# A graph layer and expert layer on one core: longer loop bodies in the edge stage, a smaller gate bias load, and blocks that end without a GpSimd drain

## The chip, the cores and the metric

The kernel runs on one core of one Trainium2 chip. The metric is the device time of one execution in microseconds. The engines are named as in the profile: PE (TensorE, the matmuls) with PEld (its weight loads), DVE (VectorE), ACT (ScalarE), POOL (GpSimd) and SP (SyncE); a "q" behind a name means the engine's sequencer, which also issues its transfers.

## The reference

There are 12500 nodes of 256 numbers and 200000 edges, sorted by their target node. In short:

```python
h = layernorm(x) @ Wn.T + bn
e = edge_attr @ We.T + be
a = leaky_relu(sum((h[src] + e) * attn))         # one score per edge
a = exp(a - segment_max(a, dst)[dst])
a = a / (segment_sum(a, dst)[dst] + 1e-16)
x = x + relu(segment_sum(h[src] * a, dst))
t = layernorm(x)
expert = argmax(softmax(t @ gate_w + gate_b)); prb = its probability
y = relu(t @ w1[expert] + b1) @ w2[expert] + b2  # 8 experts, 1954 places each
x = x + nan_to_num(y * prb, kept places only)
```

## The kernel before

The program is four blocks that follow each other. At the end of a block all five engines meet: each drains itself, the others report to POOL, and POOL then releases all of them.

`prepare` normalises the nodes, writes one row of 258 numbers per node to DRAM and makes tables for the edges. `edges` walks over 1660 steps (1563 tiles of 128 edges, and 97 more where a tile belongs to two node tiles), in 104 chunks of 16. For each step POOL gathers 128 node rows by an indirect DMA (L619), ACT makes a weighted one-hot matrix of the targets (`dist` L938, `onehot` L949), PE multiplies the two (`sums` L1019) and DVE adds the result to its node tile in SBUF (`node_sums`, L867 for the first step of a chunk and L870 for the others). Beside the steps of chunk c, DVE works out the scores of chunk c + 1 and the products of the edges of chunk c + 2 (L718): the scores begin with `raw_score` (L755), which waits until all 16 gathers of chunk c + 1 have landed (`gathered[i]`). Before each chunk DVE reads 32 registers from SBUF (L885), which say where the steps' sums lie. POOL has three chunk buffers; it may fill one again as soon as PE has used it (L617). The last chunk has 12 real steps; before the change POOL gathers 16 for it.

The order on each engine is the order of the code. The loop over the chunks is written by `in_threes`, since buffers and semaphores go round in threes: a few chunks are written out at either end and the others stand in a loop whose body holds three chunks. The loops are DVE's (chunks 3 to 92), ACT's and PE's (3 to 101), POOL's and SP's. Towards the end, SP queues three loads for the next block behind its last chunk tables: `gate_x_first`, `gate_w` and `gate_b` (L697 to L699).

`route` adds the sums to the nodes, normalises them, finds each node's expert and its place there, in 15 batches of 7 node tiles or fewer. DVE counts with `choose` and `give_slots`; POOL scatters the rows of a batch to DRAM (L1368) once DVE has the places (`slot_of`, L1273). `carry` holds the counts that go from one batch to the next. POOL then waits until its scatters have landed, and the block ends (L1068).

`experts` runs through 8 experts with 4 blocks of 492 places each. SP loads the rows (L1476 to L1479), DVE normalises them (L1658), PE turns them (L1497) and multiplies with three-part weights (L1524, L1540), and POOL scatters the result to the output (L1753).

Of the kernel before, what the change touches and what calls it, by code (L numbers as in the profile page):

```python
# [25 lines left out]
F32R = mybir.dt.float32r  # L26
ALU = mybir.AluOpType
# [4 lines left out]
P = 128  # L32
BIG = 1e30
CHUNK_STEPS = 16
# [5 lines left out]
def ceil_div(a, b):  # L40
    return -(-a // b)


class Sizes:


    def __init__(self, x, src, edge_attr, w1):
        self.nodes, self.dim = x.shape
        self.edges = src.shape[1]
        self.edge_dim = edge_attr.shape[1]  # L50
        self.experts, _, self.hidden = w1.shape
# [8 lines left out]
        assert self.last_edges < P and self.chunks > self.dot_chunks > 6  # L60
        self.step_blocks = ceil_div(self.chunks * CHUNK_STEPS, P)
# [21 lines left out]
def prepare(nc, z, x, src, dst, Wn, bn, We, be, attn, T, D):  # L83
# [5 lines left out]
    B, K, KW, U, W, NT = z.step_blocks, z.table, z.k1, z.turn, z.row, z.node_tiles  # L89
    XB, RB, HR, TR, SB = 4, 3, 4, 2, 3  # L90
# [4 lines left out]
    with ExitStack() as ctx:  # L95
        sb = lambda name, shape, dt=F32: ctx.enter_context(nc.sbuf_tensor(name, shape, dt))
# [18 lines left out]
        rows = sb("rows", [P, B, 2, P])  # L115
# [18 lines left out]
        psH = [ps(f"node_psH{i}") for i in range(HR)]  # L134
# [17 lines left out]
                                "xc_turned", "xcT_ready", "h_ready", "row_ready"))  # L152
        block = ctx.enter_context(nc.Block())

# [365 lines left out]
def early(c, k):  # L520

    return isinstance(c, int) and c < k


def in_threes(engine, start, end, group):


    numbered = lambda a, b: [(c % 3, c // 3, c) for c in range(a, b)]
    a, b = min(end, 3 * ceil_div(start, 3)), max(start, 3 * (end // 3))
    if start < a:  # L530
        group(numbered(start, a))
    if b - a > 3:
        with engine.Fori(a // 3, b // 3) as n:
            group([(i, n, 3 * n + i) for i in range(3)])
    elif a < b:
        group(numbered(a, b))
    if max(a, b) < end:
        group(numbered(max(a, b), end))


def edges(nc, z, edge_attr, x, gate_w, gate_b, T, D, acc):
# [5 lines left out]
    C, G, W, DC = z.chunks, CHUNK_STEPS, z.row, z.dot_chunks  # L547
    S = z.dim + 1
    RING = 4
    H = G // 2  # L550
    LEAD = z.node_tiles
    with ExitStack() as ctx:
# [50 lines left out]
        no_max = sb("no_max", [1, 1])  # L603
        block = ctx.enter_context(nc.Block())

        @block.gpsimd
        def _(pool):
            def group(chunks):
                for i, n, c in chunks:
                    of = lambda g: T["first_src"][:, c * G + g:c * G + g + 1] if early(c, 3) else idx[i][:, g:g + 1]  # L610
                    if not early(c, 3):
                        pool.wait_ge(idx_loaded[i], 16 * n)
                    for g in range(G):
                        if g % 4 == 0:
                            if not early(c, 3):

                                pool.wait_ge(step_summed, (c - 3) * G + g + 4)  # L617
                            pool.sem_inc(z.passed, 1)
                        pool.indirect_dma_start(rows[i][:, g, 0:W], None, D["table"][:, :],  # L619
                                                bass.IndirectOffsetOnAxis(of(g), 0)).then_inc(gathered[i], 16)  # L620

            in_threes(pool, 0, 3, group)
            in_threes(pool, 3, C, group)

        @block.sync
        def _(sp):
# [56 lines left out]
            def without_edges(chunks):  # L683
# [14 lines left out]
            sp.dma_start(T["gate_w"][:], gate_w.rearrange("(k p) e -> p k e", p=P)).then_inc(gate_loaded, 16)  # L698
            sp.dma_start(T["gate_b"][:], gate_b.rearrange("(a b e) -> a b e", a=1, b=1).to_broadcast([P, 2 * z.turn, z.experts]))\  # L699
              .then_inc(gate_loaded, 16)  # L700
# [4 lines left out]
        def _(v):  # L705
# [22 lines left out]
            def score_steps(i, n, c, columns, ahead):  # L728
# [19 lines left out]
                def raw_scores():  # L748
                    if ahead:
                        keep_dots(ahead[2])  # L750
                    v.wait_ge(gathered[i], 16 * G * (n + 1))
                    v.wait_ge(aligned_ready, c + 1)
                    if not first:
                        v.wait_ge(score_ready, c)
                    nc.vector.tensor_tensor(raw[:], rows[i][:, :, W - 1], aligned[:], ALU.add).then_inc(raw_ready, 1)  # L755

# [150 lines left out]
            in_threes(v, 0, 3, group)  # L907
            in_threes(v, 3, DC - 3, group)
            in_threes(v, DC - 3, DC - 2, group)
# [5 lines left out]
        def _(act):  # L915
# [57 lines left out]
            in_threes(act, 0, 3, group)  # L973
            in_threes(act, 3, C - 1, group)
            in_threes(act, C - 1, C, lambda chunks: group(chunks, last=True))

        @block.tensor
        def _(pe):
# [35 lines left out]
            def tile(i, c, g):  # L1014

                pe.wait_ge(onehot_ready, c * G + g + 1)
                if not (early(c, 1) and g < RING):
                    pe.wait_ge(step_added, c * G + g - RING + 1)
                nc.tensor.matmul(sums[g % RING][:, 0:S], onehot[:, g % RING, :], rows[i][:, g, 0:S],  # L1019
                                 start=True, stop=True).then_inc(step_summed, 1)  # L1020
# [34 lines left out]
def route(nc, z, x, gate_w, gate_b, w1, b1, w2, b2, T, D, acc, out, F):  # L1055
# [12 lines left out]
    with ExitStack() as ctx:  # L1068
# [19 lines left out]
        hot_all, cum_all = (sb(n, [P, E * (2 * U + 1)], BF16) for n in ("hot", "hot_sums"))  # L1088
        carry = sb("carry", [P, E])
        picked, place, over, slot_f = sb("picked", [P, E, 2 * U]), sb("place", [P, 2 * U]), sb("over", [P, 2 * U]), sb("slot_f", [P, 2 * U])  # L1090
# [13 lines left out]
        chain = sem("route_chain")  # L1104
        block = ctx.enter_context(nc.Block())
        end = lambda b: firsts[b] + sizes[b]
# [93 lines left out]
        def _(v):  # L1200
            done = [0]

            def link(instruction):
                done[0] += 1
                instruction.then_inc(chain, 1)
                v.wait_ge(chain, done[0])
# [22 lines left out]
            def choose(b):  # L1229
# [10 lines left out]
                                             wide(row[:, 0:k, RSTD]), ALU.mult))  # L1240
                nc.vector.tensor_tensor(lg, lg, gb[:, 0:k, :], ALU.add).then_inc(lg_ready, 1)
                v.wait_ge(lg_ready, b + 1)
# [41 lines left out]
            for e in range(E):  # L1284
                nc.vector.memset(share[:, :, e:e + 1], e / E)
            link(nc.vector.memset(carry[:], 0.0))
            v.wait_ge(w_summed, 1)
# [87 lines left out]
def experts(nc, z, w1, b1, w2, b2, T, D, out, F):  # L1375
# [5 lines left out]
    E, NB, K1, K2, TB, PR = z.experts, z.blocks, z.k1, z.k2, 4, z.slot_tile  # L1381
    HR, RAW, M, R = 4, 3, 2, z.slot_row
    WEIGHT, MEAN, RSTD, ID = range(z.dim, R)
    turns = E // 2
    with ExitStack() as ctx:
# [29 lines left out]
            sem("y_turned"), sem("y_scaled"))  # L1415
        block = ctx.enter_context(nc.Block())

# [71 lines left out]
        def _(pe):  # L1489
# [23 lines left out]
            def one(m, i, b, first, last):  # L1513
# [22 lines left out]
                for k in range(K2):  # L1536
                    pe.wait_ge(hT_ready, blk * K2 + k + 1)
                    for n in range(M):
# [223 lines left out]
def gnn_moe(nc, x, src, dst, edge_attr, Wn, bn, We, be, attn, gate_w, gate_b, w1, b1, w2, b2, out):  # L1762
    z = Sizes(x, src, edge_attr, w1)
    with ExitStack() as ctx:
# [24 lines left out]
        with ExitStack() as sums:  # L1789
            with ExitStack() as gnn:  # L1790
# [11 lines left out]
                    "gate_w": right("gate_weights", [P, z.k1, z.experts]),  # L1802
                    "gate_b": right("gate_bias", [P, 2 * z.turn, z.experts]),
                }
# [30 lines left out]
```

## Time and profile before

| | |
|---|---|
| Median of 3 runs | 3239.71 us (3236.94 to 3240.38) |
| The profiled execution | 3239.16 us, span 3237.4 us |
| `prepare` | 0 to 168 us |
| `edges` | 168 to 2297 us |
| `route` | 2297 to 2466 us |
| `experts` | 2466 to 3237 us |
| PE / DVE / ACT / POOL busy, whole span | 78 / 65 / 59 / 59% |

The span runs from the first to the last instruction. Busy shares are means over four stages with different limits, so they don't say which engine sets the end of one of them; that is read from the waits in each stage.

### The profile page before, as it was taken

What the parts mean: (1) busy time and instruction counts of PE and PEld (TensorE: products, weight loads), DVE (VectorE), ACT (ScalarE), POOL (GpSimd) and SP (SyncE); (2) the same over time, 40 slices, a digit from 0 to 9 for tenths busy, and PEclk for the clock granted to TensorE, in tenths of its full rate; (3) what the DMA queues carried; (4) which work ended last, traced back from release to release, by engine and by line L of the source; (5) the groups of instructions that cost most, each with busy time, mean ns of one, the idle gap of its engine ahead of it and who ended that gap; (6) DMA issues with size and microseconds to landing.
All of it is one profiled execution on the core that took longest, in us unless ns stands there. A gap on an engine that the chain in (4) does not pass through costs nothing. (4 is left out here: it accounts for less than half of the span.)

```text
span 3237.4 us, 56761 instructions
## 1 busy us (share of the span) xinstructions
PE 2529.6 (78%) x9025; PEld 1725.8 (53%) x9025; DVE 2112.1 (65%) x9709; ACT 1912.2 (59%) x4950; POOL 1912.8 (59%) x1951
## 2 busy tenths in 40 slices
PE   6937777777777777777777677775895999999997
PEld 5724444434344434434444343442684888888886
DVE  6766666666666666666666666674794666666665
ACT  3646566566666566566566566675883555555554
POOL 4077777777777777777777777777272222222222
PEclk8967666677766677677666767777656999999999
DMA  6666666566666666666555555544484212222210
GB/s 196 198 191 172 171 171 171 162 181 171 171 168 171 168 171 171 172 171 175 150 158 158 157 158 159 159 123 119 144 270 115 61 49 52 71 59 69 73 32 15
DMA packets 439742, 459.05 MB, mean 142 GB/s; under 512 B 88524, under 2 KB 370179, under 8 KB 439487
## 3 DMA queue, kind: packets, MB, share of 16 engines
q0 software_dynamic: 109776, 244.14, 27.8%
q1 hardware_dynamic: 302731, 186.22, 20.2%
q10 hardware_dynamic: 26980, 26.23, 2.6%
q14 instruction: 209, 1.71, 0.2%
q8 instruction: 46, 0.75, 0.1%
HBM read 388.31 MB, written 76.38 MB: 144 GB/s over the span
## 5 line engine op out<-in xcount | busy, mean ns | idle before, releaser
L619 POOL DMA_INDIRECT gathered<-node_rows,chunk_src x1616 | 1546.7, 957 | 492.3 <-issue 440.8
L1019 PE MATMUL sums<-gathered,onehot 128*128 128x257 f32 x3328 | 1439.0, 563 | 455.7 <-DVE node_sums L870 205.3
L1019 PEld LDWEIGHTS sums<-gathered,onehot 128*128 128x128 f32 x3328 | 779.4, 268 | 930.4 <-issue 397.1
L949 ACT ACTIVATE onehot<-dist,prob,neg_prob 128x128 f32<-128x128 f32 x1664 | 805.8, 484 | 508.2 <-PE sums L1019 501.6
L870 DVE TENSOR_TENSOR node_sums<-sums,node_sums 128x257 f32 x1560 | 648.7, 416 | 71.1 <-DVE node_sums L870 33.9
L938 ACT ACTIVATE dist<-iota,neg_pos 128x128 f32<-128x128 f32 x1664 | 643.8, 387 | 8.2 <-issue 8.1
L1753 POOL DMA_INDIRECT out<-slot_out,slot_rows x128 | 182.7, 1428 | 595.8 <-DVE slot_out L1683 363.9
L718 DVE CUSTOM_DVE_ANT_0 edge_rows<-edge_rows,we_attn 128x128 f32<-128x128 f32 x1568 | 433.2, 281 | 6.6 <-DMA edge_rows<-in_edge_attr 6.6
L1630 DVE TENSOR_TENSOR h_low<-h_raw,h_high 128x492 fp32r<-128x492 f32 x256 | 169.9, 669 | 262.6 <-ACT h_high L1592 262.4
L867 DVE SCALAR_TENSOR_TENSOR node_sums<-node_sums,factor,sums 128x257 f32 x104 | 50.2, 483 | 414.4 <-PE sums L1019 231.0
L1589 ACT ACTIVATE h_raw<-exp_psH,b1s 128x492 f32<-128x492 f32 x256 | 174.0, 680 | 102.5 <-PE exp_psH L1524 92.7
L742 DVE COPY aligned_dots<-dots 128x1 f32 x1664 | 233.2, 145 | 0.2
L1524 PE MATMUL exp_psH<-x_high,w_high 128*128 128x492 f32 x512 | 200.1, 391 | 5.2 <-issue 3.2
L1540 PE MATMUL exp_psY<-h_high,w_high 128*128 128x492 f32 x512 | 199.9, 390 | 0.0
L1524 PE MATMUL exp_psH<-x_high,w_low 128*128 128x492 f32 x512 | 198.0, 387 | 0.0
L1524 PE MATMUL exp_psH<-x_low,w_high 128*128 128x492 f32 x512 | 197.9, 387 | 0.0
L1540 PE MATMUL exp_psY<-h_high,w_low 128*128 128x492 f32 x512 | 197.1, 385 | 0.0
L1540 PE MATMUL exp_psY<-h_low,w_high 128*128 128x492 f32 x512 | 197.0, 385 | 0.0
L920 ACT ACTIVATE expd<-centred 16x128 f32<-16x128 f32 x104 | 32.1, 308 | 271.1 <-DVE centred L840 271.1
L1592 ACT ACTIVATE h_high<-exp_psH,b1s 128x492 fp32r<-128x492 f32 x256 | 173.5, 678 | 0.0
L1558 ACT ACTIVATE slot_yT<-exp_psY,b2s 128x492 f32<-128x492 f32 x64 | 42.9, 672 | 187.2 <-PE exp_psY L1540 187.2
L1368 POOL DMA_INDIRECT expert_rows<-slot_row,slot_of x98 | 99.3, 1013 | 56.5 <-issue 25.3
(230 smaller groups left out, 3132.3 us busy)
## 6 DMA issues: line engine op xcount, KB each, us to landing
edge_rows<-in_edge_attr SPq DMA_DIRECT2D x195, 512.0 KB
gathered<-node_rows,chunk_src POOLq DMA_INDIRECT x1616
w_raw<-in_L_ffn_w SPq DMA_DIRECT2D x16, 1024.0 KB, 9.4
expert_rows<-zeros SPq DMA_DIRECT2D x64, 249.8 KB
slot_rows<-expert_rows SPq DMA_DIRECT2D x31, 499.7 KB
node_rows<-node_row ACTq DMA_DIRECT2D x13, 903.0 KB, 7.9
node_x<-in_x ACTq DMA_DIRECT2D x13, 896.0 KB, 7.0
out<-slot_row SPq DMA_DIRECT2D x13, 896.0 KB, 5.2
```

Source lines behind the costliest of these rows:

```text
L619: pool.indirect_dma_start(rows[i][:, g, 0:W], None, D["table"][:, :], bass.IndirectOffsetOnAxis(of(g), 0)).then_inc(gathered[i], 16)
L718: op = nc.vector.tensor_tensor_reduce(out=ea[r][:, g % H, :], in0=ea[r][:, g % H, :], in1=T["we"][:], scale=1.0, scalar=0.0, op0=ALU.mult, ...
L742: op = nc.vector.tensor_copy(aligned[:, g:g + 1], dots[:, ds(columns[g], 1)])
L870: nc.vector.tensor_tensor(at, sums[g % RING][:, 0:S], at, ALU.add).then_inc(step_added, 1)
L938: nc.scalar.activation(dist[:, g % RING, :], T["iota"][:], ACT.Abs, bias=T["neg_pos"][:, ds(c * G + g, 1)])\
L949: nc.scalar.activation(onehot[:, g % RING, :], dist[:, g % RING, :], ACT.Relu, scale=neg_prob[i][:, g:g + 1], bias=prob[i][:, g:g + 1]).th ...
L1019: nc.tensor.matmul(sums[g % RING][:, 0:S], onehot[:, g % RING, :], rows[i][:, g, 0:S], start=True, stop=True).then_inc(step_summed, 1)
L1524: op = nc.tensor.matmul(psH[f % HR][:, 0:z.block], w[:, k, f * P:(f + 1) * P].bitcast(F32R), xT[:, k, :].bitcast(F32R), start=(k == 0 and ...
L1540: op = nc.tensor.matmul(psY[n][:, 0:z.block], w[:, k, n * P:(n + 1) * P].bitcast(F32R), h[:, k, :].bitcast(F32R), start=(k == 0 and part = ...
L1589: nc.scalar.activation(h_raw[:, f % RAW, :], psH[f % HR][:, 0:z.block], ACT.Relu, bias=b1s[i][:, f:f + 1])\
L1592: nc.scalar.activation(h_high[:, f, :].bitcast(F32R), psH[f % HR][:, 0:z.block], ACT.Relu, bias=b1s[i][:, f:f + 1]).then_inc(relu_ready, 1)
L1753: pool.indirect_dma_start(out[:, :], bass.IndirectOffsetOnAxis(xs[b][:, t, ID:ID + 1].bitcast(I32), 0), total[b % 2][:, t, :], None, bound ...
```

## The change

It has six parts. (1) `in_threes` takes a factor k, and the loops of DVE, ACT and PE in the edge stage are written with k = 4: their bodies hold 12 chunks. DVE's loop then covers chunks 12 to 83 in 6 turns (before: 30 turns of 3), ACT's and PE's 12 to 95 in 7 turns (before: 33); what lies outside is written out. POOL's and SP's loops are as before. (2) POOL gathers 12 steps for the last chunk, and PE and DVE read the twelfth where they read the later ones. (3) The gate bias is loaded once per partition (8 numbers) and spread by the add that reads it; before, each partition got 14 copies. (4) POOL is no longer drained at the end of a block. (5) `carry` is gone; the counts go from the old sums straight to the next batch's column. (6) PE does 20 matmuls at the start of `experts`, on weights that are there already, into PSUM that is written over later.

```diff
-def in_threes(engine, start, end, group):
+def in_threes(engine, start, end, group, k=1):
...
-    if b - a > 3:
-        with engine.Fori(a // 3, b // 3) as n:
-            group([(i, n, 3 * n + i) for i in range(3)])
+    if b - a > 3 * k:
+        with engine.Fori(a // (3 * k), b // (3 * k)) as n:
+            group([(i % 3, n * k + i // 3, 3 * k * n + i) for i in range(3 * k)])
...
-        block = ctx.enter_context(nc.Block())
+        block = ctx.enter_context(nc.Block(no_gpsimd_drain=True))
...
+                    real = z.steps - c * G if isinstance(c, int) and c == C - 1 else G
-                    for g in range(G):
+                    for g in range(real):
...
-            sp.dma_start(T["gate_b"][:], gate_b.rearrange("(a b e) -> a b e", a=1, b=1).to_broadcast([P, 2 * z.turn, z.experts]))\
+            sp.dma_start(T["gate_b"][:], gate_b.rearrange("(a e) -> a e", a=1).to_broadcast([P, z.experts]))\
...
-                    v.wait_ge(gathered[i], 16 * G * (n + 1))
+                    v.wait_ge(gathered[i], 16 * G * n + 16 * real)
...
-            in_threes(v, 3, DC - 3, group)
+            in_threes(v, 3, DC - 3, group, 4)
...
-            in_threes(act, 3, C - 1, group)
+            in_threes(act, 3, C - 1, group, 4)
...
-            in_threes(pe, 3, C - 1, group)
+            in_threes(pe, 3, C - 1, group, 4)
...
-                nc.vector.tensor_copy(hot[:, :, 0], carry[:])
+                if b > 0:
+                    before = sizes[b - 1]
+                    nc.vector.tensor_copy(hot[:, :, 0], hots(before)[1][:, :, before])
...
-                link(nc.vector.tensor_copy(carry[:], cum[:, :, k]))
...
+            for n in range(WARM):
+                nc.tensor.matmul(psH[n % HR][:, 0:z.block], F["w1_high"][:, 0, 0:P].bitcast(F32R),
+                                 F["w1_low"][:, 0, 0:z.block].bitcast(F32R), start=True, stop=True)
```

Three places show what moved; lines after the change are up to 9 higher. The first is POOL's order at the end of the edge stage, before:

```order
41 L533 REGISTER_ALU
42 L533 COMPARE_AND_BRANCH
43 L619 DMA gathered<-node_rows,chunk_src 128x258 x32
44 L552 UNCONDITIONAL_BRANCH
45 L1357 UNCONDITIONAL_BRANCH
46 L1363 IOTA slot_row 128x7
```

and after:

```order
41 L534 REGISTER_ALU
42 L534 COMPARE_AND_BRANCH
43 L621 DMA gathered<-node_rows,chunk_src 128x258 x28
44 L553 UNCONDITIONAL_BRANCH
45 L1366 UNCONDITIONAL_BRANCH
46 L1372 IOTA slot_row 128x7
```

Behind POOL's loop 28 gathers stand where 32 stood. The second place is DVE's scoring of the last chunk, between two of its adds, before:

```order
2026 L870 ISA
2027 L870 TENSOR_TENSOR node_sums<-sums,node_sums 128x257
2028 L755 TENSOR_TENSOR raw_score<-gathered,aligned_dots 128x16
2029 L761 SCALAR_TENSOR_TENSOR score<-raw_score 128x16
2030 L870 ISA
```

and after:

```order
5297 L878 TENSOR_TENSOR node_sums<-sums,node_sums 128x257
5298 L759 TENSOR_TENSOR raw_score<-gathered,aligned_dots 128x12
5299 L761 TENSOR_TENSOR raw_score<-gathered,aligned_dots 128x4
5300 L769 SCALAR_TENSOR_TENSOR score<-raw_score 128x16
5301 L878 ISA
```

One more small DVE instruction stands in the last scoring; it copies the twelfth step's score term to the four places behind it. The third place is PE's order where `experts` begins, before:

```order
585 L1068 UNCONDITIONAL_BRANCH
586 L1488 UNCONDITIONAL_BRANCH
587 L1497 MATMUL exp_psT<-ident,slot_xn 128x123 x8
588 L1524 MATMUL exp_psH<-x_high,w_high 128x492
589 L1524 MATMUL exp_psH<-x_low,w_high 128x492
```

and after:

```order
1113 L1077 UNCONDITIONAL_BRANCH
1114 L1497 UNCONDITIONAL_BRANCH
1115 L1556 MATMUL exp_psH<-w_low,w_high 128x492 x20
1116 L1506 MATMUL exp_psT<-ident,slot_xn 128x123 x8
1117 L1533 MATMUL exp_psH<-x_high,w_high 128x492
```

The 20 matmuls stand ahead of the first turning of rows.

## Rows read from the trace of the kernel before

**Rows 1.** Who POOL waited for, 240 to 2280 us: us in total, times, longest.

```profile
POOL gathered L619 <- issue: 438.3, 1439, 0.3
POOL gathered L619 <- PE sums L1019: 51.5, 169, 0.3
```

**Rows 2.** POOL's gathers by line: duration ns min/median/max, first and last start.

```profile
L619 POOL DMA_INDIRECT gathered<-node_rows,chunk_src x1616: 942/946/1112, 229.3 to 2267.0; - x180
```

**Rows 3.** DVE in order of time: first add of chunks 39, 41, 42.

```profile
1000.70 0.48 DVE L867 SCALAR_TENSOR_TENSOR node_sums<-node_sums,factor,sums 128x257 f32 x1 [6.35 <-issue]
...
1039.53 0.48 DVE L867 SCALAR_TENSOR_TENSOR node_sums<-node_sums,factor,sums 128x257 f32 x1 [3.07 <-PE sums L1019]
...
1062.63 0.48 DVE L867 SCALAR_TENSOR_TENSOR node_sums<-node_sums,factor,sums 128x257 f32 x1 [6.34 <-issue]
```

**Rows 4.** Who DVE waited for, 240 to 2280 us.

```profile
DVE node_sums L867 <- issue: 183.4, 29, 6.7
```

**Rows 5.** The closing branch of PE's loop, by line.

```profile
L533 PEldq COMPARE_BRANCH  x33: 76/208/231, 321.3 to 2269.9; - x33
```

**Rows 6.** DVE in order of time, end of the edge stage.

```profile
2189.84 0.18 DVE L755 TENSOR_TENSOR raw_score<-gathered,aligned_dots 128x16 f32<-128x16 f32 x1 [2.50 <-DMA gathered<-node_rows,chunk_src]
...
2209.83 0.18 DVE L755 TENSOR_TENSOR raw_score<-gathered,aligned_dots 128x16 f32<-128x16 f32 x1 [6.39 <-DMA gathered<-node_rows,chunk_src]
...
2247.75 0.18 DVE L755 TENSOR_TENSOR raw_score<-gathered,aligned_dots 128x16 f32<-128x16 f32 x1 [22.37 <-DMA gathered<-node_rows,chunk_src]
...
2263.13 0.17 DVE L755 TENSOR_TENSOR raw_score<-gathered,aligned_dots 128x16 f32<-128x16 f32 x1
...
2277.19 0.17 DVE L755 TENSOR_TENSOR raw_score<-gathered,aligned_dots 128x16 f32<-128x16 f32 x1
...
2296.20 0.43 DVE L870 TENSOR_TENSOR node_sums<-sums,node_sums 128x257 f32 x1 [0.36 <-DVE node_sums L870]
```

**Rows 7.** Transfers by issue: KB, us from issue to landing.

```profile
gate_bias<-in_L_ffn_gate_b SPq DMA_DIRECT2D x1, 56.0 KB, 21.1
```

**Rows 8.** DMA queues from 2230 to 2242 us: packets, MB, share.

```profile
q1 hardware_dynamic: 1264, 0.04, 4.6%
q0 software_dynamic: 9, 0.02, 0.8%
```

**Rows 9.** The meeting at the end of `route`, by line: ns, start.

```profile
L1068 DVEq DRAIN  x1: 2327/2327/2327, 2444.7 to 2444.7; - x1
...
L1068 POOLq DRAIN  x1: 8060/8060/8060, 2457.9 to 2457.9; - x1
...
L1068 PEldq EVENT_SEMAPHORE  x1: 51/51/51, 2466.2 to 2466.2; - x1
```

**Rows 10.** POOL's drain at the end of `edges`.

```profile
L552 POOLq DRAIN  x1: 13958/13958/13958, 2257.6 to 2257.6; - x1
```

**Rows 11.** POOL's drain at the end of `experts`.

```profile
L1385 POOLq DRAIN  x1: 703/703/703, 3236.4 to 3236.4; - x1
```

**Rows 12.** Who POOL waited for in `route`, 2297 to 2443 us.

```profile
POOL expert_rows L1368 <- DVE slot_of L1273: 20.9, 2, 20.0
```

**Rows 13.** DVE in order of time: the first batch's two `carry` copies.

```profile
2311.68 0.18 DVE L1251 CAST hot<-carry 128x8 bf16<-128x8 f32 x1
...
2312.52 0.17 DVE L1257 CAST carry<-hot_sums 128x8 f32<-128x8 bf16 x1
```

**Rows 14.** The chain that ended last, start of `experts`: start, us, what.

```profile
2466.65 3.77 DMA slot_rows<-expert_rows
...
2471.88 1.92 PE exp_psT L1497 x8
...
2475.79 12.81 PE exp_psH L1524 x48
2489.45 10.72 PE exp_psY L1540 x48
```

**Rows 15.** A stretch: us, busy (count) of PE, PEld, DVE, ACT, POOL, granted clock, DMA.

```profile
2475.70:2480.00 4.30, 4.21 (x10) 3.49 (x11) 0.00 (x0) 1.23 (x2) 0.00 (x0) 0.50 0.58 113
```

More of the change, by code:

```diff
@@ L60, in __init__ @@
         assert self.last_edges < P and self.chunks > self.dot_chunks > 6
+        assert 0 < self.steps - (self.chunks - 1) * CHUNK_STEPS <= CHUNK_STEPS
         self.step_blocks = ceil_div(self.chunks * CHUNK_STEPS, P)
@@ L522, in early @@
     return isinstance(c, int) and c < k
-def in_threes(engine, start, end, group):
+def in_threes(engine, start, end, group, k=1):
     numbered = lambda a, b: [(c % 3, c // 3, c) for c in range(a, b)]
-    a, b = min(end, 3 * ceil_div(start, 3)), max(start, 3 * (end // 3))
+    a, b = min(end, 3 * k * ceil_div(start, 3 * k)), max(start, 3 * k * (end // (3 * k)))
     if start < a:
         group(numbered(start, a))
-    if b - a > 3:
-        with engine.Fori(a // 3, b // 3) as n:
-            group([(i, n, 3 * n + i) for i in range(3)])
+    if b - a > 3 * k:
+        with engine.Fori(a // (3 * k), b // (3 * k)) as n:
+            group([(i % 3, n * k + i // 3, 3 * k * n + i) for i in range(3 * k)])
     elif a < b:
@@ L603, in edges @@
         no_max = sb("no_max", [1, 1])
-        block = ctx.enter_context(nc.Block())
+        block = ctx.enter_context(nc.Block(no_gpsimd_drain=True))
         @block.gpsimd
@@ L750, in raw_scores @@
                         keep_dots(ahead[2])
-                    v.wait_ge(gathered[i], 16 * G * (n + 1))
+                    ends_here = isinstance(c, int) and c == C - 1
+                    real = z.steps - c * G if ends_here else G
+                    v.wait_ge(gathered[i], 16 * G * n + 16 * real)
                     v.wait_ge(aligned_ready, c + 1)
@@ L754, in raw_scores @@
                         v.wait_ge(score_ready, c)
-                    nc.vector.tensor_tensor(raw[:], rows[i][:, :, W - 1], aligned[:], ALU.add).then_inc(raw_ready, 1)
+                    op = nc.vector.tensor_tensor(raw[:, 0:real], rows[i][:, 0:real, W - 1], aligned[:, 0:real], ALU.add)
+                    if real < G:
+                        op = nc.vector.tensor_tensor(raw[:, real:G], rows[i][:, real - 1:real, W - 1].to_broadcast([P, G - real]),
+                                                     aligned[:, real:G], ALU.add)
+                    op.then_inc(raw_ready, 1)
                 def scores():
@@ L1018, in tile @@
                     pe.wait_ge(step_added, c * G + g - RING + 1)
-                nc.tensor.matmul(sums[g % RING][:, 0:S], onehot[:, g % RING, :], rows[i][:, g, 0:S],
+                at = min(g, z.steps - c * G - 1) if isinstance(c, int) and c == C - 1 else g
+                nc.tensor.matmul(sums[g % RING][:, 0:S], onehot[:, g % RING, :], rows[i][:, at, 0:S],
                                  start=True, stop=True).then_inc(step_summed, 1)
@@ L1088, in route @@
         hot_all, cum_all = (sb(n, [P, E * (2 * U + 1)], BF16) for n in ("hot", "hot_sums"))
-        carry = sb("carry", [P, E])
         picked, place, over, slot_f = sb("picked", [P, E, 2 * U]), sb("place", [P, 2 * U]), sb("over", [P, 2 * U]), sb("slot_f", [P, 2 * U])
@@ L1104, in route @@
         chain = sem("route_chain")
-        block = ctx.enter_context(nc.Block())
+        block = ctx.enter_context(nc.Block(no_gpsimd_drain=True))
         end = lambda b: firsts[b] + sizes[b]
@@ L1240, in choose @@
                                              wide(row[:, 0:k, RSTD]), ALU.mult))
-                nc.vector.tensor_tensor(lg, lg, gb[:, 0:k, :], ALU.add).then_inc(lg_ready, 1)
+                nc.vector.tensor_tensor(lg, lg, gb[:].unsqueeze(1).to_broadcast([P, k, E]), ALU.add).then_inc(lg_ready, 1)
                 v.wait_ge(lg_ready, b + 1)
@@ L1285, in _ @@
                 nc.vector.memset(share[:, :, e:e + 1], e / E)
-            link(nc.vector.memset(carry[:], 0.0))
+            link(nc.vector.memset(hots(sizes[0])[0][:, :, 0], 0.0))
             v.wait_ge(w_summed, 1)
@@ L1381, in experts @@
     E, NB, K1, K2, TB, PR = z.experts, z.blocks, z.k1, z.k2, 4, z.slot_tile
-    HR, RAW, M, R = 4, 3, 2, z.slot_row
+    HR, RAW, M, R, WARM = 4, 3, 2, z.slot_row, 20
     WEIGHT, MEAN, RSTD, ID = range(z.dim, R)
@@ L1415, in experts @@
             sem("y_turned"), sem("y_scaled"))
-        block = ctx.enter_context(nc.Block())
+        block = ctx.enter_context(nc.Block(no_gpsimd_drain=True))
         def number(m, i, b):
@@ L1802, in gnn_moe @@
                     "gate_w": right("gate_weights", [P, z.k1, z.experts]),
-                    "gate_b": right("gate_bias", [P, 2 * z.turn, z.experts]),
+                    "gate_b": right("gate_bias", [P, z.experts]),
                 }
```

## The prediction

> **What bounds the kernel now.** I read the stages first, then, inside the edge stage, the waits engine by engine, because the change's largest part is there. The question is which engine never waits.
>
> It is POOL. Over the edge stage its waits are all 0.3 us or shorter [rows 1]: that is the pause between two gathers, and no buffer or index ever holds it. Its 1616 gathers from 229.3 to 2267.0 us [rows 2] make 2037.7 / 1615 = 1.262 us each, 20.2 us per chunk of 16.
>
> DVE is the next slowest. Its first adds of chunks 39, 41 and 42 [rows 3] show an ordinary chunk of (1039.53 - 1000.70) / 2 = 19.4 us and one of 23.1 us where a turn of its loop ends. Before the first add of an ordinary chunk DVE is idle 3.07 us, after a loop's turn 6.34 us. The whole stage has 29 such long waits, 183.4 us [rows 4]. So going back in the loop costs DVE 3.3 us, and its mean chunk is 61.93 / 3 = 20.6 us, a little more than POOL's 20.2. DVE falls behind through the loop and catches up in the last chunks, which have no edge products left. There it waits for gathers: the scoring of chunks 99 and 100 begins at 2189.84 and 2209.83 us, each at the end of a wait for the gathers [rows 6], and 20.0 us apart, which is POOL's pace at that point. All that DVE lost in its loop has been made up by then.
>
> Then comes one more wait, 22.37 us long, before the scoring of chunk 101 at 2247.75 us [rows 6]. The gate bias load lies there: 56 KB that take 21.1 us to land [rows 7]. Between 2230 and 2242 us the queue of SP's loads moves 1264 packets of together 0.04 MB while the gathers' queue moves 9 [rows 8]; 12 us at POOL's pace are 9 gathers of 128 rows each. So the gathers are held behind many tiny packets, although POOL went on issuing them.
>
> At the end of `route`, DVE is drained by 2447.0 us, but POOL's own drain runs 8.06 us from 2457.9, and the meeting opens only at 2466.2 [rows 9]. From there on `experts` is bound by PE, apart from its first 10 us [rows 14].
>
> **The change part by part.**
>
> *Loop bodies of 12 chunks.* DVE goes back 5 times where it went back 29 times: 24 x 3.3 = 79 us of DVE's idle time go. Until chunk 100 none of it reaches the end, because the gathers cover it: DVE is then done earlier and waits longer for `gathered`. I take 0. If POOL were not in the way it would be worth up to 79 us. ACT and PE pay almost nothing to go back now (0.2 us for PE [rows 5]). Their long bodies may cost them what DVE's costs it, between 0.2 and 3.3 us, 6 times each; at 5 of these DVE goes back at the same chunk and is later anyway, and the sixth lies under the same spare time of 20.2 - 19.4 = 0.8 us per chunk. I take 0.
>
> *Gate bias and the last chunk's four gathers.* With 128 pieces in place of 1792 the 22.4 us wait goes. Chunk 101 may even be 4.6 us late for the other loads, since the next gathers decide: chunk 102's scoring begins at 2209.83 + 40.0 = 2249.8. For chunk 103 the gathers allow 2209.83 + 60.0 - 4 x 1.25 = 2264.8. DVE allows 2249.8 + 15.4 = 2265.2, where 15.4 is the step from 2247.75 to 2263.13, a scoring that follows one that waited [rows 6]. Before, it was 2277.19. From there to the end of the last add it is 2296.63 - 2277.19 = 19.4 us [rows 6]. I add 0.2 for the second add of the last scoring (a row of this size takes 0.17) and 0.6 for the pace after a wait, which is up to 15.4 - 14.1 = 1.3 us slower. The stage's last add then ends at 2285.4 instead of 2296.6: **-11.2 us**, with bounds of -10.5 and -12. The four gathers alone would give nothing without the bias, because DVE is the late one there.
>
> The Trainium skill (DMA: Bandwidth & Descriptors, "Queues, rings and completion order") says that each DMA engine takes turns between the queues that have work, a packet at a time. By that rule the bias load would not shut the gathers out, and what it gives back would be smaller; the trace has 9 gather packets in 12 us, so here it does. The measurement decides, and the rule stands among the rivals.
>
> *No drain of POOL.* At the end of `route` the meeting needs POOL's last wait, over at 2457.9, and no more: **-8.1 us** [rows 9]; bounds 0 (the time comes back in another wait) and -8.1. At the end of `edges` the drain ends at 2257.6 + 14.0 = 2271.6, under DVE's adds, which now end at 2285: 0 [rows 10]. In `prepare` other engines are later too: 0. At the very end: **-0.7 us** [rows 11].
>
> *`carry`.* Batches follow each other at POOL's pace: in `route` POOL waited for places 20.9 us, of which 20.0 are the wait for the first batch [rows 12]. So only the first batch counts. It loses two small copies of 0.18 and 0.17 us, which overlap their neighbours [rows 13]: **-0.2 us**.
>
> *20 matmuls ahead of `experts`.* Until 2480.0 PE had the lower clock level, 1.2 GHz (granted 0.50), at some 0.41 us per matmul [rows 15]; the first 48 took 12.81 us, the next 48 at the higher level 10.72, or 0.223 each [rows 14]. The 20 take 20 x 0.41 = 8.2 us if the level never rises, and some 6.3 if it rises after 4. PE was free for 2471.88 - 2466.2 = 5.7 us, so rows are turned 0.6 to 2.5 us later. In return there is up to 12.81 - 10.72 = 2.1 us, and up to 1 of the 1.92 us of turning. Bounds +2.5 and -2.5; I take **-0.8**, as before the level rose some 8 us after PE's first instruction and the new work can only bring that forward.
>
> Sum: -11.2 - 8.1 - 0.7 - 0.2 - 0.8 = -21.0 us, from 3239.16 us of the profiled execution to 3218.2. The median of the runs is 0.55 us higher than that execution, which makes 3218.7; I say 3218.5.
>
> **The rivals.**
>
> *The drain's time comes back* (8%): POOL's first work in `experts`, or a wait in the meeting, takes the 8.1 us. For it: nothing shows what the drain waits for. Against: POOL's last wait for landed scatters ended before it. 3218.5 + 8.1 = 3226.6.
>
> *The bias is not what holds the gathers* (7%): the 22 us wait stays, as turn-taking between queues would have it, and DVE remains 11.2 us late. 3229.7. Against it stand the 9 packets of rows 8.
>
> *POOL's pace moves* (10%). One gather takes 942 to 1112 ns [rows 2]. With DVE's order now tied to the gathers, collisions could be more or fewer. Pace between 20.0 (as at the end [rows 6]) and 20.4 us per chunk is +-0.2 x 95 = +-19 us: 3199 or 3237. The Trainium skill (SBUF — State Buffer, "SBUF: two separate sides") says that GpSimd and VectorE share a port, and that while VectorE holds it in a two-port mode GpSimd is shut out for that whole instruction, and the other way round. No run here shows the port itself; the gathers of this trace differ by at most 0.17 us.
>
> *The long bodies starve the engines* (4%), which ends on the other side. Instructions come in straight order now and three engines need new ones all the time. If each chunk had one stall like the one of going back, 3.3 us, DVE's chunk would be 19.4 + 3.3 = 22.7, POOL would wait, and 93 chunks x 2.5 less the 18 us or so that the last chunks absorb make some +215, so 3430. It decides from 0.8 us of stall per chunk for DVE to be the bound, and from about 1.2 for the whole to be slower. Against: DVE's present body has no wait of this kind except where it goes back [rows 4].
>
> *DVE's 79 us count after all* (3%): 3218.5 - 79 = 3140. Rows 1 speak against it.
>
> **How the numbers follow.** My forecast keeps 68%: 3218.5, itself good to 3213 to 3223. The range of 3210 to 3229 takes in the first rival, nearly the second, and half of what POOL's pace could do. About 0.2% (6.5 us) is what a measurement of this kernel can tell from no change. Faster by more: the forecast, the first two rivals, the quick half of the third, some of its slow half, and the last: 92%. Within it: 4%. Slower: 4%.
>
> **What the changed profile would show.** DVE's waits for `issue` fall to 5; its waits for gathers, now a few at the stage's end, come to some 50 to 90 us and stand all over it; POOL still never waits longer than 0.3 us. `gate_bias` lands in a few us, and the last add ends near 2285. The meeting at the end of `route` opens within 0.5 us of POOL's last landed scatter. PE's first 48 matmuls of `experts` take under 12.8 us. The forecast is wrong if POOL waits for PE, if a gather's mean leaves 1.25 to 1.27 us, or if a wait of 8 us stands elsewhere around 2450.

## The result, and the profile after

| | before | changed |
|---|---|---|
| median of 5 runs, us | 3236.94 | 3207.84 (3206.04 to 3210.74) |
| ratio, 95% interval | | 0.9906 [0.9893, 0.992] |
| profiled execution: its time, its span, us | 3239.16, 3237.4 | 3208.85, 3207.1 |
| mean granted clock of TensorE | 0.780 | 0.781 |

The change takes 29.1 us off the median (30.4 us by the ratio, 25.9 to 34.6), and 30.3 us off the profiled execution. The forecast was a gain of 21.0 us, to 3218.5; the median lies 10.7 us below that, and 2.2 us below the range. Of these 10.7 us, 8.1 are gain that the forecast did not have. The other 2.6 are no part of the change: the forecast counted from 3239.5 us, and the five runs of the kernel before have a median of 3236.94 where its first three had 3239.71. A second set of runs of the changed kernel (e5_same, below) gave 3210.36 us and a ratio of 0.991 [0.9895, 0.9925].

Where it came from, in stretches that meet end to end; each time is the difference of two starts or ends in the two traces:

| stretch | before | after | difference | forecast |
|---|---|---|---|---|
| start of the span to POOL's first gather | 168.43 | 167.21 | -1.2 | 0 |
| first gather to the scoring of chunk 100 | 2041.40 | 2038.92 | -2.5 | 0 |
| that scoring to the end of the last add | 86.80 | 74.36 | -12.4 | -11.2 |
| last add to the end of POOL's last wait in `route` | 161.18 | 159.79 | -1.4 | -0.2 |
| that wait to the first load of rows in `experts` | 8.43 | 0.34 | -8.1 | -8.1 |
| that load to the end of TensorE's last matmul | 755.25 | 751.22 | -4.0 | -0.8 |
| to the end of the span | 15.87 | 15.21 | -0.7 | -0.7 |

The forecast's -11.2, -8.1 and -0.7 are there, the first of them 1.2 us larger. The four other stretches, too, gain more than was forecast, by 1.2 to 3.2 us each. The first two of these gains are within scatter: over all profiles of this study the first gather starts at 164.8 to 170.2 us, and from it to the scoring of chunk 100 it takes 2036.7 to 2043.4 us. Now the views.

Who POOL and DVE waited for in the edge stage of the changed kernel, 240 to 2262 us (us in total, times, longest), which answers to [rows 1] and [rows 4]. POOL first:

```profile
POOL gathered L621 <- issue: 452.6, 1486, 0.3
POOL gathered L621 <- PE sums L1028: 35.6, 117, 0.3
```

Then DVE:

```profile
DVE node_sums L875 <- PE sums L1028: 325.0, 101, 6.7
DVE raw_score L759 <- DMA gathered<-node_rows,chunk_src: 135.0, 74, 6.0
```

Beside DVE's 183.4 us of `issue` [rows 4], the kernel before had these two rows, 240 to 2280 us:

```profile
DVE node_sums L867 <- PE sums L1019: 222.5, 72, 3.6
DVE raw_score L755 <- DMA gathered<-node_rows,chunk_src: 33.3, 5, 22.4
```

POOL still never waits longer than 0.3 us. The `issue` row for DVE's first adds is gone, but its long waits are not: five of 6.2 to 6.7 us stand at 690.6, 932.6, 1174.3, 1416.5 and 1659.0 us, one turn of 12 chunks apart. The view now puts them down to PE, which comes round its own loop at the same chunks. The first of them:

```profile
690.56 0.48 DVE L875 SCALAR_TENSOR_TENSOR node_sums<-node_sums,factor,sums 128x257 f32 x1 [6.41 <-PE sums L1028]
```

In all, DVE's waits before its first adds fell from 183.4 + 222.5 = 405.9 us to 325.0, by 81 us, where the prediction had 79. Its waits for gathers rose from 33.3 us to 135.0, in 74 places, up to 6 us each. What DVE saved at the loop's turns is spent in waiting for POOL.

DVE in order of time at the end of that stage, which answers to [rows 6] (in brackets the idle time before and what ended it):

```profile
2206.13 0.18 DVE L759 TENSOR_TENSOR raw_score<-gathered,aligned_dots 128x16 f32<-128x16 f32 x1 [5.25 <-DMA gathered<-node_rows,chunk_src]
...
2227.28 0.18 DVE L759 TENSOR_TENSOR raw_score<-gathered,aligned_dots 128x16 f32<-128x16 f32 x1 [5.98 <-DMA gathered<-node_rows,chunk_src]
...
2246.07 0.18 DVE L759 TENSOR_TENSOR raw_score<-gathered,aligned_dots 128x16 f32<-128x16 f32 x1 [4.13 <-DMA gathered<-node_rows,chunk_src]
...
2261.52 0.17 DVE L759 TENSOR_TENSOR raw_score<-gathered,aligned_dots 128x12 f32<-128x12 f32 x1 [0.38 <-DMA gathered<-node_rows,chunk_src]
2261.61 0.15 DVE L761 TENSOR_TENSOR raw_score<-gathered,aligned_dots 128x4 f32<-128x4 f32 x1
```

The 22.37 us wait of chunk 101 is now 5.98, and the last two scorings follow at 18.8 and 15.45 us. The load that stood in the way, in the transfers by issue (KB, us to landing), answers to [rows 7]:

```profile
gate_bias<-in_L_ffn_gate_b SPq DMA_DIRECT2D x1, 4.0 KB, 5.4
```

The meeting at the end of `route` by line (ns, start us), which answers to [rows 9]: POOL's last wait is over at 2440.2, and the others leave at 2440.6 without a drain of POOL between.

```profile
L1077 DVEq DRAIN  x1: 2327/2327/2327, 2427.2 to 2427.2; - x1
L1077 POOLq COMPARE_BRANCH  x1: 38/38/38, 2440.2 to 2440.2; - x1
```

The chain that ended last at the start of `experts` (start, us, what), which answers to [rows 14]:

```profile
2440.66 6.01 PE exp_psH L1556 x20
2446.67 0.44 PE exp_psT L1506 x4
2447.13 1.24 DVE x_high L1624 x2
2448.37 1.17 DVE x_low L1635 x2
2449.53 0.14 issue
2449.67 12.47 PE exp_psH L1533 x48
2462.14 0.84 PE exp_psT L1506 x8
2462.99 10.71 PE exp_psY L1549 x48
```

Three stretches there (us, then busy time and count of PE, PEld, DVE, ACT and POOL, the granted clock, DMA share, GB/s), which answers to [rows 15]:

```profile
2443.50:2450.30 6.80, 4.64 (x25) 3.84 (x25) 4.50 (x9) 0.00 (x0) 0.00 (x0) 1.00 0.65 166
2450.30:2453.80 3.50, 3.50 (x11) 2.77 (x10) 0.45 (x1) 1.23 (x2) 0.00 (x0) 0.51 0.57 102
2453.80:2462.00 8.20, 8.20 (x39) 6.88 (x38) 4.78 (x10) 7.31 (x12) 0.00 (x0) 1.00 0.48 133
```

The higher level, 2.4 GHz, comes at 2443.5, some 3 us after the first of the 20 matmuls; TensorE then pauses for 2.16 us until DVE has split the rows, the lower level returns for some 3.5 us, and the first 48 matmuls gain only 0.3 us.

That leaves most of the 4.0 us of `experts`. The chain of the kernel before, further on, has the missing piece. TensorE's loop over pairs of experts turns there once:

```profile
2836.27 10.71 PE exp_psY L1540 x48
2846.99 3.22 issue
2850.21 4.27 PE exp_psH L1524 x18
```

In the changed kernel's chain the same place has no such row:

```profile
2809.98 10.72 PE exp_psY L1549 x48
2820.70 4.00 PE exp_psH L1533 x18
```

So 3.2 us at the turn of a loop that the change does not touch are gone.

### The profile page after: what moved, and what is told of

Read it like the earlier page. It is cut to its first block and busy times, and to the rows that moved or that the text cites. A ratio compares the mean times of both kernels' runs of the same rounds, so it can differ in the third digit from the quotient of the medians.

```text
span 3207.1 us, 55859 instructions
## 1 busy us (share of the span) xinstructions
PE 2523.1 (79%) x9045; PEld 1709.8 (53%) x9045; DVE 2114.7 (66%) x9694; ACT 1905.8 (59%) x4950; POOL 1904.7 (59%) x1947
## 5 line engine op out<-in xcount | busy, mean ns | idle before, releaser
L1028 PE MATMUL sums<-gathered,onehot 128*128 128x257 f32 x3328 | 1407.1, 552 | 431.8 <-DVE node_sums L878 229.5
L1028 PEld LDWEIGHTS sums<-gathered,onehot 128*128 128x128 f32 x3328 | 764.8, 262 | 872.7 <-ACT onehot L957 463.0
L991 PE MATMUL psA<-ident,score 128*16 128x128 f32 x104 | 39.7, 382 | 126.8 <-DVE score L769 125.9
```

## The experiments

Each kernel was timed in turn with the kernel before on one chip, and its ratio is to that; medians of different groups also carry a drift between chips (the kernel before had 3238.21, 3242.94 and 3238.69 us in the three groups). An interval reaches 0.0009 to 0.0016 to either side, 3 to 5 us, so the smaller effects are read in the traces.

### Undoing one part of the changed kernel

**e1_threes.** The same diff stands for all three engines:

```diff
-            in_threes(v, 3, DC - 3, group, 4)
+            in_threes(v, 3, DC - 3, group)
```

> The changed kernel with the loops of VectorE, ScalarE and TensorE back at 3 chunks a turn, all else kept. The forecast (long bodies give nothing, the gathers cover VectorE) says the same time as the changed kernel, 3207.8 us, with VectorE's gather waits gone and its 29 waits at the loop's turn back. The rival (the long bodies let VectorE run ahead, which changes where its instructions meet the gathers and so their pace) says about 2.5 us more, 3210.3, with the gathers of chunks 3 to 97 back at 20.20 us per chunk from 20.18. The long turn of TensorE's loop in the experts stage (3.2 us in the kernel before, none in the changed one) should stay away if it hangs on where that loop's head lies in TensorE's code, which here is neither the place of before nor that of after; if it comes with short edge loops, it is back and the time is 3211.

Measured: 3212.21 us, 0.9918 [0.9904, 0.9933], which is 0.0012 or 3.9 us above the changed kernel's ratio, less than the intervals tell apart. There is no stall at the turn in `experts`, and the gathers take 20.191 us per chunk. It is repeated as e6_threes.

**e2_big_bias.**

```diff
-            sp.dma_start(T["gate_b"][:], gate_b.rearrange("(a e) -> a e", a=1).to_broadcast([P, z.experts]))
+            sp.dma_start(T["gate_b"][:], gate_b.rearrange("(a b e) -> a b e", a=1, b=1).to_broadcast([P, 2 * z.turn, z.experts]))
```

> The changed kernel with the gate bias loaded 14 times over again, in 1792 pieces of 32 bytes, all else kept. The forecast says that the load holds the last gathers for some 12 us and VectorE's last scorings with them: 11 to 12.4 us more, 3219 to 3220. The rival (turn-taking of the queues, so that the bias is not what holds the gathers) says 0 to 2 us more, at most 3210. A third possibility: with VectorE no longer behind, the load comes 4 us earlier and holds gathers all the same, so the loss is the whole 12 us and more, as nothing is left to hide it.

Measured: 3218.95 us, 0.9936 [0.9923, 0.995], which is 0.0030 or 9.7 us above the changed kernel's ratio. DVE in order of time has the old wait back, before the same chunk:

```profile
2242.30 0.18 DVE L759 TENSOR_TENSOR raw_score<-gathered,aligned_dots 128x16 f32<-128x16 f32 x1 [22.76 <-DMA gathered<-node_rows,chunk_src]
```

The last add ends at 2290.18, 9.7 us later than in the changed kernel; counted from the scoring of chunk 100 it takes 86.06 us against 74.36, 11.7 us more, as expected. The bias holds the gathers, and the rival that it does not is out. How the load holds them is not shown: in the kernel before its packets kept the DMA engines only 4.6% busy [rows 8].

**e3_drain.** All four stages have `nc.Block()` in place of `nc.Block(no_gpsimd_drain=True)`.

> The changed kernel with POOL's drains back at the ends of all four stages, all else kept. The forecast says 8.1 us more at the end of route and 0.7 at the very end, nothing at the ends of prepare and edges: 3216.6. The rival for the 1.2 us by which the first gather came earlier in the changed kernel (that prepare's drain was not free) says another 1.2, 3217.8, with the first gather at 168.4 instead of 167.2. If at the end of edges VectorE, now done 16 us earlier, no longer covers POOL's drain there (14 us from about 2249 would end at 2263, VectorE's last add at 2280), it would show as a meeting that opens later; I expect that it does not.

Measured: 3217.62 us, 0.9931 [0.9918, 0.9945], 0.0025 or 8.1 us above the changed kernel's ratio. The drains at the ends of `edges` and `route`, by line (ns, start):

```profile
L553 POOLq DRAIN  x1: 18559/18559/18559, 2240.8 to 2240.8; - x1
...
L1077 POOLq DRAIN  x1: 8060/8060/8060, 2437.2 to 2437.2; - x1
```

The first ends at 2259.4, hidden under DVE, whose last add ends at 2277.35; the second is all on the path. The drain of `prepare` runs from 73.2 to 78.4 us and the meeting there opens at 165.1, so it costs nothing. The first gather starts at 165.90 us, earlier than in the changed kernel, so the 1.2 us there are scatter. From TensorE's last matmul to the end of the span it takes 15.99 us against 15.21.

**e4_no_warm.** `WARM` is 0 in place of 20.

> The changed kernel without the 20 matmuls ahead of experts. The forecast says 0.8 us more, 3208.6: the first 48 matmuls at 12.8 us instead of 12.47 and the first turning of rows a little slower. The rival (the 20 matmuls are what took the 3.2 us stall at the turn of TensorE's loop in experts away, by shifting its code by 40 instructions) says 4.0 us more, 3211.8, with the stall back in the chain.

Measured: 3210.35 us, 0.9911 [0.9897, 0.9924], and no stall. Without the 20 matmuls it stays away, and without the long bodies (e1_threes) as well, so neither is needed for it. The matmuls' own worth is in the traces: from the first load of rows to the end of the first 48 matmuls it takes 22.4 to 23.1 us in the four profiles without them (before, b1_loops, b2_pad, this one; mean 22.8) and 20.7 to 21.6 in the seven that have the 20 in this place and no padding (mean 21.2): 1.6 us.

### One part put into the kernel before

**b1_loops.** The three `in_threes(..., 4)` calls and the function, nothing else of the change.

> The kernel before with the long loop bodies alone (12 chunks a turn on VectorE, ScalarE and TensorE). The forecast says no change, 3238, as the gathers cover all that VectorE gains. Two rivals. That the gathers become quicker because VectorE's instructions meet them elsewhere: 2 to 4 us less, with the gathers of chunks 3 to 97 at 20.16 to 20.18 us per chunk. That the code of TensorE, longer by the long bodies, moves the head of its loop in experts away from the end of a 16 KB packet of instructions: the 3.2 us stall at that loop's turn goes, 3235. Both: 3231 to 3233. That VectorE's 79 us count after all would be 3160.

Measured over 11 runs: 3236.32 us, 0.9981 [0.9972, 0.999], so 6.2 us less (3.2 to 9.1). The stall is gone, and the profiled execution has the gathers at 20.156 us per chunk. The forecast's 0 for the long bodies fails here.

**b2_pad.** Only TensorE's program gets longer, by instructions that do nothing:

```diff
             count(last)
+            for _ in range(60):
+                pe.wait_ge(w_centred, K)
```

> The kernel before with 60 waits that are already met (30 instructions) added to TensorE's program at the end of route, where it waits some 20 us for POOL anyway; no work is changed. If the 3.2 us stall at the turn of TensorE's loop in experts hangs on where the loop's head lies in its code, it goes and the time falls by 3.2 us, to 3235. If the stall belongs to the loop's turn as such, it stays and the time is that of before, 3238.

Measured over 11 runs: 3238.39 us, 0.9985 [0.9976, 0.9994], 4.9 us less (1.9 to 7.8). The chain at the turn:

```profile
2837.44 10.72 PE exp_psY L1542 x48
2848.16 0.05 issue
2848.21 4.26 PE exp_psH L1526 x18
```

Thirty idle instructions ahead of a loop take 3.2 us out of it.

**b3_stall_back.** The changed kernel with `range(340)` at the same place.

> The changed kernel with 340 waits that are already met (170 instructions) added to TensorE's program at the end of route, where it waits some 15 us for POOL anyway; counted modulo 256 instructions of 64 bytes, this puts the head of its loop in experts 2 instructions from where it lay in the kernel before. By the theory of the code's place the stall is back, about 3 us at the turn of that loop, and the time is 3211. If the stall went for another reason (the 20 matmuls, the missing drains, another state of the queues at that moment), it stays away: 3208.

Measured: 3222.59 us, 0.9935 [0.9921, 0.9949]. The chain at the turn:

```profile
2830.28 2.69 issue
2832.97 5.44 PE exp_psH L1535 x18
```

The stall is back. The rest of the 9.4 us above the changed kernel's ratio: the padding took some 18 us and brought TensorE 2.7 us late to the meeting at the end of `route`, which I had not reckoned with; the clock had its lower level from 2832.4 to 2835.8 around the stall's end, so the next 18 matmuls took 5.44 us and not 4.00; and 2.6 us are not told apart from scatter in the edge stage.

**b4_warm2.** 18 matmuls ahead of the first turning of rows, 5 behind it.

> The changed kernel with 18 of the matmuls ahead of the first turning of rows instead of 20, and 5 more between it and the first product, where TensorE waits 2.1 us for VectorE. In the changed kernel the clock rose at 2443.5, fell at 2450.3 after that pause and rose again at 2453.8. If the pause is what let it fall, it stays up and the first 48 matmuls take 10.9 instead of 12.48 us: 1.6 us less, 3206.2. If it falls for another reason, the time is 3207.8, or a little more for work that comes between the rows and the product.

Measured: 3213.58 us, 0.9906 [0.9891, 0.9921], the ratio of the changed kernel. The first 48 matmuls took 10.90 us, as expected, but so they did in e1_threes, e3_drain, e5_same, e6_threes and e7_sixteen, which have the pause. So the pause alone does not make the clock fall, and what part it has in that is left open.

### Side by side on one chip

**e5_same.** The changed kernel, unaltered.

> The changed kernel itself, unaltered, beside the next three on one chip, so that small differences can be read without the drift from chip to chip. Its ratio to the kernel before was 0.9906 [0.9893, 0.992]; I expect it within that interval, the gathers of chunks 3 to 97 at 20.15 to 20.22 us per chunk, no stall at the turn of TensorE's loop in experts, and the first 48 matmuls at 12.47 or at 10.90 us, as the clock falls or not.

Measured for e5_same: 3210.36 us, 0.991 [0.9895, 0.9925]; gathers at 20.171 us per chunk. The chain at the start of `experts`, of the same kernel as above:

```profile
2443.86 7.26 PE exp_psH L1556 x20
...
2454.13 10.90 PE exp_psH L1533 x48
```

Here the clock rose at 2449.5, later than before, and stayed, though TensorE paused for 2.17 us. So the 20 were slower and the 48 faster: 18.16 us together against 18.48.

**e6_threes.** The diff of e1_threes.

> The changed kernel with the three loops back at 3 chunks a turn, once more, beside the changed kernel on the same chip. The forecast (the long bodies give nothing): the same time as e5_same within 1.5 us. The rival (the long bodies make the gathers a little quicker): 2 to 4 us slower than e5_same.

Measured for e6_threes: 3212.94 us, 0.9919 [0.9906, 0.9933], 2.6 us over e5_same in the median, though the runs of the two overlap (3210.03 to 3214.01 and 3205.82 to 3212.09). Its DVE waits have all the loop's turns back:

```profile
DVE node_sums L875 <- issue: 183.2, 29, 6.6
```

DVE's waits before its first adds come to 406.1 us here and to 325.6 in e5_same. So 80.5 us of waits on DVE cost the whole kernel some 2.6 us, by a measurement that can't tell this from nothing.

**e7_sixteen.** `real = G` on POOL and DVE and `at = g` on TensorE: four gathers of padding again.

> The changed kernel with all 16 gathers for the last chunk, whose last four steps are padding, all else kept. In the changed kernel the last scoring waited 0.7 us for the gathers, so four more of 1.25 us should put it 5.0 us later: 5.0 us above e5_same. If VectorE decides there and not the gathers, as it did in the kernel before, 0 to 1 us.

Measured: 3215.62 us, 0.9928 [0.9915, 0.9942], 5.3 us over e5_same. The last scoring waits for its gathers 5.04 us:

```profile
2268.60 0.18 DVE L759 TENSOR_TENSOR raw_score<-gathered,aligned_dots 128x16 f32<-128x16 f32 x1 [5.04 <-DMA gathered<-node_rows,chunk_src]
```

**e8_best.** The 18 and 5 matmuls of b4_warm2, and on ScalarE, TensorE and VectorE:

```diff
-                    for g in range(G):
+                    for g in range(z.steps - c * G if last else G):
                         tile(i, c, g)
```

> The changed kernel with two additions: the steps of the last chunk that are padding left out on ScalarE, TensorE and VectorE too (four adds of some 0.56 us each on VectorE, behind which the stage ends), and the 20 matmuls as 18 ahead of the first turning of rows and 5 behind it. 2.2 us for the adds and up to 1.6 for the clock: 2.2 to 3.8 us below e5_same, if the last adds are what the end of the edge stage waits for and TensorE's loop in experts does not come to lie at the end of a packet again (by count it does not).

Measured: 3202.85 us, 0.9894 [0.9879, 0.991]: 7.5 us below e5_same in the median, though the two intervals overlap. From the last scoring to the last add it takes 17.7 us, against 20.4 in e5_same and 19.0 to 20.7 in the other profiles with the small bias load and 12 gathers: the left-out adds are worth some 1.2 to 3 us. From the first load of rows to the end of the first 48 matmuls it takes 20.7 us against 21.2, which is within the scatter above. Its profiled execution also has the first gather 3.5 us earlier, which no edit explains. It has the lowest median of the study.

## Why the prediction was wrong

**The step that failed is the first term: "Loop bodies of 12 chunks ... I take 0."** It asked only what the long bodies do inside the edge stage. There it had the mechanism right: DVE lost 81 us of waits and spent them on waiting for gathers. But put into the kernel before alone, the long bodies give 6.2 us (3.2 to 9.1), and about half of that lies in `experts`, 550 us behind the end of the edge stage: a longer program for TensorE moves every later piece of its code. I had written that `experts` is bound by TensorE apart from its first 10 us [rows 14], and had looked at no row behind these 10 us; the chain had 3.22 us of `issue` at 2846.99. The 20 matmuls lengthen TensorE's program too, and the stall stays away without the long bodies (e1_threes). So in the whole change these 3.2 us belong to either part, and what the sum lacked is a term for the length of TensorE's code.

What the runs show of this stall: it has nothing to do with the work. b2_pad takes it away with idle instructions, b3_stall_back brings it back with others, and of all fourteen profiles only the kernel before and b3_stall_back have it.

The size of a piece of code comes from the trace. A turn of that loop is 1927 instructions in 188.5 us, and between 2870 and 3040 us of the kernel before TensorE's instruction queue (q8) moved 7 packets, 0.11 MB. That is 16 KB a packet, and an estimate of 1740 / 7 = 248 instructions; I take 256 of 64 bytes. Counted from the program modulo 256 (a matmul is a weight load and a product, each twice where it multiplies full float32), the head of TensorE's loop in `experts` lies at 199 in the kernel before and at 197 in b3_stall_back, the two with a stall. It lies at 27 in the changed kernel, 229 in b2_pad, 240 in b1_loops, 242 in e1_threes, 243 in e4_no_warm, 33 in b4_warm2 and 13 in e8_best, none of which has one.

The DMA queues from 2842.5 to 2850.5 us of the kernel before (packets, MB) and the branch at the loop's end (ns, start) show the mechanism. First the queues:

```profile
q8 instruction: 2, 0.03, 1.9%
```

Then the branch:

```profile
L1443 PEldq COMPARE_BRANCH  x2: 83/1932/3780, 2842.9 to 3031.4; - x2
```

Going back takes 3.78 us, and TensorE has as much queued matmul work ahead, so this alone hides; it takes 3.36 us in the changed kernel too. All fourteen profiles have the two packets. In the kernel before they start 1.07 and 4.61 us behind the start of the branch, in the changed kernel 0.99 and 4.10. What differs is what TensorE can do meanwhile. In the kernel before only three instructions run behind the branch (four in b3_stall_back) before TensorE has none left, and it stands until 1.6 us after the second packet's end: these are the 3.22 us. If the block ends there, at 202 by the count above, some 170 instructions or more are left behind the head in the kernels without a stall, and in the changed kernel's trace the matmuls run on while the second packet comes. The Trainium skill (Runtime: NRT & Kernel Launch, "Instruction fetch mechanics") says that instructions come in blocks of 16 KiB and that a branch to one that is not held waits for it. The trace agrees, with 2 packets of together 0.03 MB and a branch of 3.78 us; that the place of the head within the block decides is what b2_pad and b3_stall_back add.

The other half of the 6.2 us is smaller than the runs can settle. Three comparisons without a stall on either side have one sign: e5_same against e6_threes gives 2.6 us, b1_loops against b2_pad 2.1, and the changed kernel against e1_threes 3.9 by the ratio. The gathers of chunks 3 to 97 took 20.191 to 20.203 us per chunk in the four profiles with short loops and 20.152 to 20.219 in the ten with long ones (means 20.197 and 20.175; over 95 chunks 2.1 us). The profiles do not settle the sign, as two with long bodies (20.211 in b3_stall_back, 20.219 in b4_warm2) are slower than all four with short ones. I had such a pace as a rival of either sign and up to 19 us with 10%; a gain of some 2 us is likely from the times, and its cause was not tried.

**Gate bias and four gathers, -11.2.** Right in mechanism. Undoing the bias costs 9.7 us by the ratio and undoing the four gathers 5.3; the two do not add up, as with the large bias the last scoring no longer waits for a gather. The profile shows -12.4 for both. The last scoring came 15.45 us after the one before it, against 15.4 in the sum; the sum had DVE decide there, and by 0.38 us it was the gathers. The other 1.2 us lie behind it: from the last scoring to the last add it took 18.97 us, against 19.4 + 0.2 + 0.6 = 20.2 in the sum, and 19.0 to 20.7 in the profiles named under e8_best.

**No drain, -8.1 and -0.7, and 0 at the ends of `edges` and `prepare`.** Right: 8.43 us between POOL's wait and the next load became 0.34, and e3_drain brings back 8.1 by the ratio, with the same 8.06 us drain on the path. The rival that the time comes back elsewhere is out.

**`carry`, -0.2.** From the last add to the first scatter it takes 20.41 us in the three profiles with `carry` and 20.13 to 20.20 in the eleven without. What the sum lacked is another 1.2 us on POOL in `route`: first to last scatter takes 139.1 to 139.3 us in the three and 138.0 to 138.2 in the eleven. No run undoes `carry` alone, but each other part is undone in one of the eleven, so these 1.2 us go with it. Most of them are at the end, beside VectorE's two passes over the first weights. There one IOTA and one scatter of POOL take 1.09 and 2.36 us in the kernel before (0.16 and 0.97 elsewhere); in the changed kernel two scatters take 1.38 and 2.10. That the passes stretch them is not shown by a run.

**20 matmuls, -0.8.** The sign was right; the traces give -1.6 (e4_no_warm has the same by its ratio, within its interval), inside the bounds.

**The promised signs.** POOL's waits, the meeting and the last add (2280.5, promised near 2285) came as said or better. So did DVE's five long waits, though the list puts them down to PE and no longer to `issue`. DVE's waits for gathers are 135.0 us, more than the 50 to 90 promised.

With -6.2 for the long bodies (3 us to either side), the forecast's -11.2, -8.1 and -0.7, and -0.2 and -1.2 for `route` and -1.6 for the matmuls, the sum is -29.2, against a median that fell by 29.1. So close a match is luck: the first term alone is good to 3 us, and with the profile's -12.4 in place of -11.2 the sum is -30.4.

## What to carry to other kernels

Read the chain that ended last to its end, also behind the stages that a change touches, and price every row of `issue` at a loop's turn: a change of code length in one stage can remove or bring it in another. A few idle instructions ahead of the loop, where the engine waits anyway, tell such a stall from real work, and can be kept as the remedy. When a view no longer names a wait, look whether it stands under another name: DVE's five long waits went from `issue` to PE. Work taken from an engine that waits for another bought almost nothing here (81 us of DVE's waits: 2 to 4 us, not clear of noise), while one small load of many tiny pieces in the wrong place cost 10.

## What the runs showed of the hardware that was not expected

A loop's turn on TensorE in `experts` costs 0 or 3.2 us by where the head lies in its code: 30 idle instructions ahead of it decide. A load of 1792 pieces of 32 bytes let 9 packets of the gathers through in 12 us, beside 1264 of its own queue, with the DMA engines some 5% busy. POOL's drain after indirect transfers took 18.6 us at the end of `edges` when it began at 2240.8, and 8.06 us at the end of `route`, after POOL had waited for its transfers to land. The granted clock at the start of `experts` differed between executions of one kernel (the first 48 matmuls took 12.47 or 10.90 us). The start of the first gather differed by 5 us over the profiles of the study.
